# An order of its own for every engine, a divided projection, and two of eight score tiles biased by GpSimd

**Profiler page.** The page is one execution under the profiler, slowest core; times in us unless marked ns, Lnnn a source line. Parts: engine busy times, 40 slices in busy tenths (PEclk is TensorE's granted clock), DMA queues, the critical chain, the costliest instruction groups (busy, mean ns, idle before and its releaser), DMA issues.

```text
span 393.5 us, 4483 instructions; the slowest of 8 cores (389.6 to 393.5 us)
## 1 busy us (share of the span) xinstructions
PE 311.4 (79%) x1696; PEld 120.0 (31%) x1696; DVE 273.9 (70%) x404; ACT 187.5 (48%) x245; POOL 87.5 (22%) x89
## 2 busy tenths in 40 slices
PE   0297996868798997878729869688998999989970
PEld 0134442321122222212102223123345454454430
DVE  6988535448888876898827868575335778589947
ACT  4483311114445444345436867678624366588121
POOL 6616400000202102128422077124301101000003
PEclk9988999975999999999987999699998999999995
DMA  6800699930000395512970450000000000000004
GB/s 151 210 0 5 142 211 203 211 40 0 0 3 0 76 209 113 177 66 52 198 149 2 142 160 1 0 3 0 2 0 0 2 0 2 0 2 0 0 0 160
DMA packets 11940, 26.49 MB, mean 67 GB/s; under 512 B 6864, under 2 KB 8912, under 8 KB 10896
## 3 DMA queue, kind: packets, MB, share of 16 engines
q1 hardware_dynamic: 11792, 26.20, 29.1%
q10 hardware_dynamic: 128, 0.02, 0.0%
HBM read 24.47 MB, written 1.70 MB: 67 GB/s over the span
## 4 chain that ended last, share of the span: by engine, by line
PE 36%; issue 24%; DVE 21%; DMA 7%; ACT 7%; POOL 3%; SPq 1%; ACTq 1%; DVEq 0%; POOLq 0%
PE ring L821 8%; PE ring L803 8%; DVE ring L1078 6%; DMA bias<-tab 5%; PE acc L734 5%; DVE zp L1085 5%; PE ring L719 3%; PE ring L785 3%; POOL zp L612 2%; PE ring L675 2%; ACT zp L916 2%; PE ring L702 1%; DVE qk L420 1%; DVE zp L1020 1%; DVE xo L1253 1%
## 5 line engine op out<-in xcount | busy, mean ns | idle before, releaser
L916 ACT ACTIVATE zp<-zp 128x1024 f32<-128x1024 f32 x64 | 66.9, 1053 | 75.0 <-DVE zp L1085 56.9
L1078 DVE CUSTOM_DVE_ANT_1 ring<-ring,bias 128x1024 f32<-128x1024 f32 x64 | 77.1, 1246 | 24.9 <-PE ring L702 20.0
L1085 DVE TENSOR_TENSOR zp<-ring,bias 128x1024 f32<-128x1024 f32 x56 | 67.3, 1216 | 10.0 <-PE ring L719 9.6
L734 PE MATMUL acc<-zp,v 128*64 128x512 f32 x256 | 71.6, 640 | 1.5 <-ACT zp L916 1.5
L719 PE MATMUL ring<-qk 64*128 64x512 f16 x384 | 56.3, 402 | 12.2 <-ACT zp L907 5.7
L612 POOL TENSOR_TENSOR zp<-zp,bias 128x1024 f32<-128x1024 f32 x8 | 18.9, 2357 | 122.0 <-ACT zp L907 122.0
L675 PE MATMUL ring<-xn,room 128*128 128x512 f16 x144 | 35.1, 394 | 6.1 <-DVE qk L1055 2.1
L803 PE MATMUL ring<-xn,room 128*128 128x512 f16 x144 | 31.9, 379 | 0.7 <-DVE xn L411 0.7
L702 PE MATMUL ring<-qk 64*128 64x512 f16 x128 | 20.5, 395 | 12.1 <-DVE cm L1078 4.0
L719 PEld LDWEIGHTS ring<-qk 64*128 64x128 f16 x384 | 14.9, 96 | 48.5 <-DVE cm L1078 13.4
L888 ACT ACTIVATE qk<-ring,qkb 128x1024 f16<-128x1024 f32 x8 | 8.9, 1114 | 43.5 <-PE ring L675 43.5
(11 more groups left out here) (143 smaller groups left out, 404.7 us busy)
## 6 DMA issues: line engine op xcount, KB each, us to landing
bias<-tab SPq DMA_DIRECT2D x16, 952.0 KB, 13.8
room<-L_ffn_W SPq DMA_DIRECT2D x2, 2304.0 KB, 10.7
room<-L_conv_qkv_w SPq DMA_DIRECT2D x1, 1728.0 KB, 10.8
t<-x SPq DMA_DIRECT2D x3, 512.0 KB, 6.9
out<-t SPq DMA_DIRECT2D x6, 256.0 KB, 2.0
qk<-L_conv_proj_w SPq DMA_DIRECT2D x2, 288.0 KB, 9.1
qk<-ct ACTq DMA_DIRECT2D x16, 1.0 KB
sums<-xo SPq DMA_DIRECT2D x14, 2.0 KB, 2.0
```

Of the source, the lines that this page charges most:

```text
L734: last = nc.tensor.matmul(acc[SEAT * hh:SEAT * (hh + 1), f, :], v[:, j, 2 * p + hh, :], zp[:, (u * NT + j) % Z, hh, :], start=j == 0, stop ...
L916: nc.scalar.activation(probs(u, tile), probs(u, tile), ACT.Exp, scale=SCALE).then_inc(S["p_ready"], 1)
L1078: nc.vector.tensor_tensor_reduce(out=image(buf[:, :]), in0=image(buf[:, :]), in1=max_bias(u, hh, i), scale=1.0, scalar=-3.0e38, op0=ALU.ad ...
L1085: nc.vector.tensor_tensor(lines(probs(u, j)), image(buf[:, :], 2), score_bias(u, j), ALU.add)\
```

**Old kernel.**

| | us |
|---|---|
| time, median of 3 runs (394.42 to 394.94) | 394.79 |
| the profiled execution's own time | 395.2 |
| its span on the slowest core, 7 (cores: 389.6 to 393.5) | 393.5 |
| PE busy | 311.4 (79%) |
| VectorE (DVE) busy | 273.9 (70%) |
| ScalarE (ACT) busy | 187.5 (48%) |
| GpSimd (POOL) busy | 87.5 (22%) |
| mean granted TensorE clock, die 0 and die 1 | 0.946, 0.946 |

**Task.**

```python
def _relative_bias(h, w, mlp_w1, mlp_b1, mlp_w2, mlp_b2):      # per pair of tokens, per head
    ...
    rel = rel / denom
    hidden = jax.nn.gelu(rel @ mlp_w1 + mlp_b1, approximate=False)
    bias = hidden @ mlp_w2 + mlp_b2
    return jnp.transpose(bias, (2, 0, 1))

def _L0_conv_ref(x, qkv_w, qkv_b, proj_w, proj_b, mlp_w1, mlp_b1, mlp_w2, mlp_b2):
    ...
    attn = jnp.einsum('bhnd,bhmd->bhnm', q * scale, k)
    attn = attn + _relative_bias(h, w, mlp_w1, mlp_b1, mlp_w2, mlp_b2)[None]
    attn = jax.nn.softmax(attn, axis=-1)
    out = jnp.einsum('bhnm,bhmd->bhnd', attn, v)
    out = out.transpose(0, 2, 1, 3).reshape(b, n, c)
    out = out @ proj_w + proj_b
    ...

def _L0_ffn_ref(x, W1, b1, W2, b2):      # _bitlinear: signs of W less its group mean; absmax scaling of the result
    h = _bitlinear(x, W1, b1)
    h = jax.nn.gelu(h, approximate=False)
    out = _bitlinear(h, W2, b2)
    return out

x = x + _L0_conv_ref(_ln_c(x), ...)
t = _to_tokens(x)
t = t + _L0_ffn_ref(_ln_t(t), ...)
```

**Modification.** The one list is replaced by four written lists, for PE, DVE, ACT and POOL. A step now counts exponentials and products by their place in those lists. Tiles 1 and 4 of every unit go the way of the former tile 4, and their exponentials stand later in ScalarE's list. The query and key projections are divided in two steps, a half of the tokens each (`qkh`, `qk`); those of pairs 1 to 3 and the last value tile are placed among the units. The output projection is divided in pairs 0 to 2 (`pa`) and pair 3 (`pb`), each with a PSUM tile and a residual addition of its own. At the start all eight chunks of the bias table and its two copies out of PSUM are put ahead of the channel means' matmuls and the centring; the first block's loads are issued half by SyncE and half by ScalarE, and the second block's at once behind them. The sums of a unit are sent by ScalarE's queue instead of SyncE's.

```diff
@@ -55,9 +55,7 @@
 RING = 3
 QBUF = PAIRS
-POOL_TILE = 4
 KEEP = 6
-AHEAD = 2
 Z = 5
 UNITS = 2 * PAIRS
 QH, QL, KH, KL = range(4)
...
-BESIDE = {
-    (1, 1): [("sums", 0)],
-    (1, 3): [("ot", 0)],
...
-def attention_steps():
...
-    for u in range(UNITS):
-        for j in range(NT):
-            out += [("s", u, j)]
-            last = u * NT + j - 2
-            if last >= 0:
-                out += [("pv", *divmod(last, NT))]
-            n = (u + 1) * NT + j + AHEAD
-            if n % 2 == 0:
-                out += maxima[n:n + 2]
-            if j == NT - AHEAD - 1 and u + 1 < UNITS:
-                out += [("ct", u + 1)]
-            out += BESIDE.get((u, j), [])
-    return out
+def order(text):
+    steps = []
+    for word in text.split():
+        kind = word.rstrip("0123456789.")
+        steps.append((kind, *(int(n) for n in word[len(kind):].split(".") if n)))
+    return steps
+PE_ORDER = order("""
+    qkh0.0 qkh1.0 qkh0.1 qk0.0 qk1.0 qk0.1 m0.0 m0.1 m0.2 m0.3 v0 m0.4 m0.5 m0.6 m0.7 v1 ct0 m1.0 m1.1 v2 s0.0 s0.1
+    s0.2 s0.3 m1.2 qkh1.1 m1.3 qk1.1 v3 m1.4 s0.4 m1.5 pv0.0 m1.6 m1.7 pv0.2 s0.5 pv0.1 ct1 s0.6 m2.0 qkh0.2 m2.1
+    qk0.2 s0.7 pv0.3 pv0.5 s1.0 m2.2 pv0.4 s1.1 s1.2 m2.3 m2.4 pv0.6 s1.3 qkh1.2 m2.5 qk1.2 pv0.7 s1.4 pv1.0 m2.6
+    m2.7 s1.5 pv1.2 m3.0 pv1.1 s1.6 ct2 pv1.3 s1.7 m3.1 qkh0.3 m3.2 qk0.3 pv1.5 s2.0 pv1.4 m3.3 s2.1 s2.2 pv1.6 m3.4
+    rb0 m3.5 s2.3 qkh1.3 m3.6 qk1.3 pv1.7 pv2.0 m3.7 s2.4 m4.0 pv2.2 ct3 m4.1 m4.2 s2.5 pv2.1 s2.6 pv2.3 s2.7 m4.3
...
+DVE_ORDER = order("""
+    qk0.0 qk1.0 m0.0 qk0.1 m0.1 m0.2 m0.3 v0 m0.4 m0.5 m0.6 m0.7 v1 m1.0 m1.1 v2 s0.0 s0.2 s0.3 m1.2 m1.3 qk1.1 v3
+    m1.4 m1.5 m1.6 m1.7 s0.5 s0.6 m2.0 m2.1 qk0.2 s0.7 s1.0 m2.2 s1.2 m2.3 m2.4 s1.3 m2.5 qk1.2 m2.6 m2.7 s1.5 m3.0
+    s1.6 s1.7 m3.1 m3.2 qk0.3 s2.0 m3.3 s2.2 ot0 m3.4 rb0 m3.5 m3.6 s2.3 qk1.3 m3.7 m4.0 m4.1 s2.5 m4.2 s2.6 s2.7
...
+ACT_ORDER = order("""
+    qk0.0 qk1.0 qk0.1 ct0 s0.1 e0.0 e0.2 qk1.1 e0.3 s0.4 e0.1 ct1 e0.5 e0.6 qk0.2 e0.4 e0.7 s1.1 e1.0 e1.2 e1.1
+    qk1.2 s1.4 sums0 e1.3 e1.5 ct2 e1.4 qk0.3 e1.6 s2.1 e2.0 lift e1.7 e2.2 qk1.3 e2.3 s2.4 e2.1 ct3 e2.5 e2.4
+    parts0 e2.6 e2.7 s3.1 sums1 e3.0 s3.4 e3.2 e3.1 sums2 e3.3 ct4 parts1 e3.5 e3.4 e3.7 e3.6 s4.1 e4.2 e4.0 s4.4
...
+POOL_ORDER = order("""
+    s0.1 s0.4 s1.1 s1.4 s2.1 s2.4 s3.1 parts0 s3.4 fold0.0 fold0.1 fold0.2 s4.1 s4.4 parts1 s5.1 parts2 pads s5.4
+    fold1.0 fold1.1 fold1.2 s6.1 parts3 s6.4 parts4 split s7.1 parts5 parts6 s7.4 parts7 rest1.0.0 rest1.1.0""")
 FIRST = [("mean", 0, 0), ("mean", 0, 1), ("var", 0, 0), ("var", 0, 1), ("rstd", 0, 0), ("rstd", 0, 1)]
-LATE = [("gam", 0)] + [("f2", m, f) for f in range(2) for m in range(KC)] + [("gam", 1)]
-STEPS = attention_steps() + tail_steps()
+LATE = [("gam", 0)] + [("fb", m, f) for f in range(2) for m in range(KC)] + [("gam", 1)]
+POOLED = [tuple(at) for kind, *at in POOL_ORDER if kind == "s"]
+E_AT = {tuple(at): n for n, at in enumerate(at for kind, *at in ACT_ORDER if kind == "e")}
+PV_AT = {tuple(at): n for n, at in enumerate(at for kind, *at in PE_ORDER if kind == "pv")}
...
-            eng.wait_ge(S["pv_done"], n - Z + 1)
+            eng.wait_ge(S["pv_done"], PV_AT[divmod(n - Z, NT)] + 1)
...
-            load_bias(0)
...
+            load_bias(sp, 0, range(RT // 2))
+            load_bias(sp, 1, range(RT))
...
+        def next_bias(p):
+            u = 2 * p - 3
+            for j in range(NT):
+                if (u, j) not in POOLED:
+                    read(sp, ("s", u, j))
+            sp.wait_ge(S["pool_added"], sum(at <= (u, NT - 1) for at in POOLED))
+            load_bias(sp, p, range(RT))
+        next_bias(2)
+        load_weights(0)
+        next_bias(3)
+        load_weights(1)
+        load_weights(2)
...
-        def project_qk(s, p):
-            buf, done = taken(pe, ("qk", s, p))
...
+        def project_qk(s, p, f):
+            buf, done = taken(pe, ("qk", s, p)) if f == 0 else (tiles[PLACE["qk", s, p][0]], ready[PLACE["qk", s, p][0]])
...
+            if f == 1:
+                last.then_inc(done, 1)
+        def project_first(s, p):
+            project_qk(s, p, 0)
+        def project_second(s, p):
+            project_qk(s, p, 1)
...
         def max_scores(u, n):
-            if n % 2:
-                return
             p, f = unit(u)
+            i, hh = divmod(n, 2)
             if n == 0:
-                for side in range(2):
-                    read(pe, ("qk", side, p))
-            both = [taken(pe, ("m", u, n + hh)) for hh in range(2)]
-            at = N - (f * HT2 + n // 2 + 1) * P
+                pe.wait_ge(S["qh_ready"], 2 * (p + 1))
+            buf, done = taken(pe, ("m", u, n))
+            at = N - (f * HT2 + i + 1) * P
             for e in range(2):
-                for hh, (buf, done) in enumerate(both):
-                    last = nc.tensor.matmul(buf[:, half(e)], qk[seat(hh), p, QH, at:at + P],
-                                            qk[seat(hh), p, KH, half(e)], start=True, stop=True)
-                    if e == 1:
-                        last.then_inc(done, 1)
+                last = nc.tensor.matmul(buf[:, half(e)], qk[seat(hh), p, QH, at:at + P], qk[seat(hh), p, KH, half(e)],
+                                        start=True, stop=True)
+            last.then_inc(done, 1)
...
-            pe.wait_ge(S["p_ready"], u * NT + j + 1)
-            if j == 0:
+            pe.wait_ge(S["p_ready"], E_AT[u, j] + 1)
+            first, last_one = PV_AT[u, j] == u * NT, PV_AT[u, j] == u * NT + NT - 1
...
-                                        zp[:, (u * NT + j) % Z, hh, :], start=j == 0, stop=j == NT - 1)
+                                        zp[:, (u * NT + j) % Z, hh, :], start=first, stop=last_one)
...
-        def project_out(m, f, early=False):
-            step = ("early", m, f) if early else ("proj", m, f)
-            first = early or ("early", m, f) not in PLACE
-            buf, done = taken(pe, step) if first else (tiles[PLACE[step][0]], ready[PLACE[step][0]])
-            if (m, f) == (0, 0):
+        def project_out(step, m, f, pairs):
+            buf, done = taken(pe, (step, m, f))
+            if m == 0:
                 pe.wait_ge(S["wp_low"], 1)
-            for p in range(0 if first else PAIRS - 1, PAIRS - 1 if early else PAIRS):
+                pe.wait_ge(S["xo_low"], 2 * pairs[-1] + f + 1)
+            for p in pairs:
                 for n, (w, part) in enumerate(((wph, 0), (wpl, 0), (wph, 1))):
-                    if m == 0 and p in (0, PAIRS - 1) and n != 1:
-                        pe.wait_ge(S[("xo_high", "xo_low")[part]], UNITS - 1 + f if p else UNITS - 3 + f)
                     last = nc.tensor.matmul(buf[:, 0:HALF], w[:, p, m * P:(m + 1) * P], xo_parts[:, p, f, part, :],
-                                            start=p == n == 0, stop=p == PAIRS - 1 and n == 2)
-            if not early:
-                last.then_inc(done, 1)
-        def project_early(m, f):
-            project_out(m, f, early=True)
+                                            start=p == pairs[0] and n == 0, stop=p == pairs[-1] and n == 2)
+            last.then_inc(done, 1)
+        def project_most(m, f):
+            project_out("pa", m, f, range(PAIRS - 1))
+        def project_last(m, f):
+            project_out("pb", m, f, range(PAIRS - 1, PAIRS))
...
+        pe.wait_ge(S["mlp2_in"], 16 * (RT + 1))
+        for c in range(TCH):
+            table_chunk(c)
         for f in range(2):
             means(0, f)
-        pe.wait_ge(S["mlp2_in"], 16 * (RT + 1))
-        for c in range(EARLY_CHUNKS):
-            table_chunk(c)
         for f in range(2):
             variances(0, f)
-        for c in range(EARLY_CHUNKS, TCH):
-            table_chunk(c)
...
+        def scores_out(u, j):
+            buf, done = filled(act, ("s", u, j))
+            probs_free(act, u, j)
+            nc.scalar.activation(probs(u, j), buf[:, :].rearrange("p (h n) -> p h n", h=2), ACT.Copy).then_inc(done, 1)
         def exponentials(u, j):
-            if j == POOL_TILE:
-                buf, done = filled(act, ("s", u, j))
-                probs_free(act, u, j)
-                nc.scalar.activation(probs(u, j), buf[:, :].rearrange("p (h n) -> p h n", h=2), ACT.Copy)\
-                    .then_inc(done, 1)
-                return
-            for tile in (POOL_TILE, j) if j == POOL_TILE + 1 else (j,):
-                if tile == POOL_TILE:
-                    act.wait_ge(S["pool_added"], u + 1)
-                else:
-                    read(act, ("s", u, tile))
-                nc.scalar.activation(probs(u, tile), probs(u, tile), ACT.Exp, scale=SCALE).then_inc(S["p_ready"], 1)
+            if (u, j) in POOLED:
+                act.wait_ge(S["pool_added"], POOLED.index((u, j)) + 1)
+            else:
+                read(act, ("s", u, j))
+            nc.scalar.activation(probs(u, j), probs(u, j), ACT.Exp, scale=SCALE).then_inc(S["p_ready"], 1)
...
+            if u < LAST:
```

(146 more changed lines are left out.)

176 lines of the change are left out of this document (70 added, 106 removed).

**Effect.** Run time went down by 8.1%.

The changed kernel takes 362.57 us (median of 8 runs, 362.09 to 363.88) against 394.87 us (median of 10): a ratio of 0.9186, 95% interval 0.9172 to 0.9200, 32.3 us less. The profiled execution took 362.56 us, with a span of 360.8 us on its slowest core.

The account below looks back on a forecast made before the run. The prediction saw the bias wait as the limit ahead of attention and no engine full within it. Its sum, 394.8 - 12 (early table) - 6 (second pooled tile, orders) + 2 (divided projection), gave about 379 us, range 368 to 391.

Parts of the forecast that it names:

- the early table: Ahead of attention: table write starts at about 21 us, first maximum at about 49, first score at about 70, some 20 us earlier.
- half of the 15 us of PE work pushed behind the first score: In attention: half of the pushed projections and value tile vanishes in PE's idle gaps, about 36 us; net gain about 12 us.
- the second pooled tile, the later exponentials and the separate orders: In attention's units: DVE loses 9.7 us of work and stalls go; 6 us gained, before 2 us for the divided projection.
- the first term: Start of the kernel: scores some 20 us earlier through the early table, less pushed PE work not hidden; net about 12 us.
- the divided output projection: In the output projection: its six extra residual additions on DVE cost 2 us.
- The other side: In attention: fixed orders fit badly, probability buffers held longer, each unit loses 3 us, about 399 us; chance of slower 0.08.

**Why the time fell twice as far as predicted.**

The main cause of the 32.3 us is the order of the steps, ahead of the first score and within the units. With the written orders, and the early table, the sums' queue and one pooled tile a unit (a score tile that GpSimd biases) held the same, the kernel takes 367.9 us instead of 396.8: 28.9 us (27.1 against the kernel before, 395.0 in the same round). In five units, from ScalarE's copy of unit 2's maxima to that of unit 7's, PE does almost the same matmuls in 113.1 us instead of 132.2 and idles 4.7 us instead of 28.2; with the bias table as late as before, that stretch still takes only 114.9 us. Not tried apart from the order are the divided projections and the maxima made one tile at a time, which came with them. They allow finer places in the lists, and both add work: six residual additions (4.0 us of VectorE), and 35.9 us of PE for the maxima's matmuls instead of 20.5.

- **That the early table (the bias table written to DRAM some 15 us earlier) brings the first maximum to about 49 us and the first score to about 70: right.** Measured 49.81 and 70.23 us. Also right, in kind: it counts only together with the rest. In the old list the early table gave nothing (394.95 us), since six projections and four value tiles stood ahead of the first score there, which came at 88.8 us; taken out of the changed kernel it costs 14.6 us (377.20 us).
- **That half of the 15 us of PE work pushed behind the first score vanishes in attention's gaps, net 12 us: right in size for the wrong reason.** The gain up to ScalarE's copy of unit 2's maxima is 13.5 us. But pushing the projections is worth only 3.2 us (365.81 us with them back in front), and in the old list's units the same push, with the early table, left 1.9 us (393.10 us): the lead of 17.3 us at unit 0's copy was 2.9 at unit 2's. That the 12 us came out is luck. The idle time of the old units was no room for more work: between those two copies it was 7.8 us before and 8.1 with the pushed work in. PE stood at steps whose input was late, and pushed work did not get in there.
- **That the second pooled tile, the later exponentials and the separate orders give 6 us: the step that failed.** This term of the sum was sized far too low, by VectorE's relief of 9.7 us. From unit 2's copy on, where the early start no longer counts, 19 us were gained. VectorE's relief is the small share: with one pooled tile the kernel takes 367.94 us, 5.4 more. Exponentials and products in tile order cost 4.1 us (366.67 us). The orders carry the rest: 28.9 us, with the 14.6 us of the early table, which they make usable and the first term had counted, within it. The trace of before had shown about 36 us of PE idle time in attention (35.3 by all the windows from 90 to 290 us); I used that number for the pushed work alone and never asked what an order that avoids the waits would save. The five units between the two copies alone gave 19.1 us.
- **That the divided output projection costs 2 us for its six more residual additions: not borne out.** The additions are there, 12 of them with 8.1 us of VectorE instead of six with 4.1. But from unit 7's copy to the first feed-forward matmul 48.95 us pass instead of 48.25, 0.7 us more, with the second pooled tile and all else of the change in it; what the division does by itself was not tried. The sum had no term for the maxima made a tile at a time, although PE's busy time in the five units rose from 104.1 to 108.4 us.
- **The other side, that two pooled tiles and the fixed orders hold the probability buffers longer and cost each unit 3 us, 399 us in all: it did not happen.** (24 us on top of the forecast would be 403 us, not 399.) In the changed kernel PE waited for the exponentials 2.4 us in all of attention.

Two explanations that I formed on seeing the two traces fell as well. VectorE had waited 7.16 us for the row sums' transfer, queued behind bias loads, and the change moves that transfer to another queue; in the old list this move alone left the wait at 7.83 us and cost 1.9 us. What helps is to ask for the sums later: three tiles later in the old list, it gave 4.0 us (391.04 us), while a wait of 4.05 us for the bias appeared in its place. In the changed kernel such a transfer still takes up to 12.4 us, and no engine waits for it. And PE had waited for ScalarE's late copy of the pooled tile. I had put that at 13.4 us, but this adds the weight loads' waits to the matmuls'; PE's own were 5.7 us, four times. With the copy one place earlier in ScalarE's list the kernel took 6.7 us more (403.50 us against 396.80), since ScalarE then stood 12.7 us until PE had made the scores.

Shown, then, is that the orders as a whole carry the gain, that the early table needs them, and what single parts cost when they are taken out of the changed kernel. Those prices don't add up to the whole, and which places in the four lists matter most was not resolved.

The Trainium skill ("Perfetto Trace Analysis", Optimization Strategy) advises to find the gaps on the engine that sets the pace, see which semaphore ends them and make what it depends on start sooner or finish faster. This case's trace agrees that the gaps on PE, 28.2 of 132.2 us, were the reserve. The run with the earlier copy shows the limit of taking them one at a time.

**What to carry to other kernels.**

When no engine is full and each waits for the others, take the idle time of the busiest one over the whole stage (here 35 us of 200) as the most that a better order may give, and size a reordering by it, not by the work that it takes off a less busy engine. In the five units measured here 19.1 of 28.2 us came back. Place each step where its input is surely there: here a step three tiles later gained 4.0 us and one a place earlier lost 6.7, because an engine that takes its list in order and waits for one early step holds back all behind it. An earlier start counts only if what follows can take it in; look where the lead is lost, with a mark that every unit has. And count what a finer step costs: four matmuls of two heads in turn took 0.61 us, and two of one head took 0.60.

**What was unexpected of the hardware.**

A small transfer on another queue did not pass a large one. The two 2 KB transfers of the sums took 14.7 us from issue to landing behind a bias block's four loads (952 KB each) on SyncE's queue, and up to 15.5 us when ScalarE's queue issued them; the median of all 14 was 2.0 us on either. In the latter run the sums, issued at 189.34 us, landed at about 204.8 us; the four loads had been issued from 182.84 us on, and the slowest took 20.7 us. The Trainium skill ("DMA: Bandwidth & Descriptors", Issuing engines are not separate DMA queues) says that transfers of both run on the same 16 DMA engines and interleave, and that a second issuer saves only the time to issue. The measured times, 14.7 and 15.5 us, agree that the second issuer saved nothing; that interleaving lets a small transfer through they do not show.

A long idle of PE cost more than itself. In the kernel before, PE waited 6.26 us for the inverse row sums, until 206.15 us. Windows around this wait (busy time by engine, then PE's granted clock, the third number from the right):

```profile
199.00:206.00 7.00, 0.88 (x5) 0.08 (x1) 0.20 (x2) 1.06 (x1) 1.22 (x1) 0.85 0.72 140
206.00:209.00 3.00, 2.85 (x22) 1.89 (x22) 1.78 (x2) 1.21 (x2) 0.00 (x0) 0.50 0.02 5
209.00:211.00 2.00, 2.00 (x8) 0.29 (x4) 1.23 (x1) 1.39 (x3) 0.00 (x0) 0.56 0.01 1
211.00:214.00 3.00, 3.00 (x22) 0.81 (x20) 2.17 (x3) 2.59 (x4) 1.53 (x2) 1.00 0.00 0
```

PE came back at the lower of its two levels (0.50, which is 1.2 GHz of 2.4) and was at the full one from 211 us on. Six score matmuls took 1.46 us at 208.05 and 0.81 at 211.53. So this wait cost its length and, by an estimate, about 2 us more: 206.15 to 211 us, 4.85 us, at about half speed. Taking it out alone gave less, 4.0 us, since another wait came in its place. In the changed kernel such idle stretches are gone, and the mean granted clock between unit 2's copy and unit 7's was 0.98, before 0.95; how much of the gain this is was not measured.
